# A three-stage change: keys negated and repeated on chip, encoder additions by DMA, a real part accumulated in PSUM

### What is the reference?

```python
def enc(W1, b1, g, be, W2, b2):
    h = gelu(_ln(x @ W1.T + b1, g, be))
    return (h @ W2.T + b2).reshape(Bsz, N, D)
...
ar = einsum('bhnd,bhmd->bhnm', qr, kr) + einsum('bhnd,bhmd->bhnm', qi, ki)
ai = einsum('bhnd,bhmd->bhnm', qi, kr) - einsum('bhnd,bhmd->bhnm', qr, ki)
w = softmax(sqrt(ar ** 2 + ai ** 2 + 1e-08) * HD ** (-0.5))
...
R = einsum('bnd,ned->bne', attn_r, int_Wr) - einsum('bnd,ned->bne', attn_i, int_Wi)
I = einsum('bnd,ned->bne', attn_r, int_Wi) + einsum('bnd,ned->bne', attn_i, int_Wr)
...
phase = arctan2(Ii * Rj - Ri * Ij, Ri * Rj + Ii * Ij)
f = cos(phase) * strength[..., None]
sup_r = einsum('bijd,bjd->bd', f, R)
sup_i = einsum('bijd,bjd->bd', f, I)
norm = sqrt(sum(sup_r ** 2 + sup_i ** 2) + 1e-08)
```

### What was edited?

The second form of the keys is made on chip from the first: ScalarE writes the negated half, VectorE copies the other, and the projections no longer write the negated tile. In the encoders' half 1 three of the seven pairs of additions are accumulating DMAs. In superposition ScalarE negates both halves of the imaginary operand, so that TensorE sums the real part in one bank; VectorE's subtraction and the minimum with 1.0 go; the operand is loaded into the place of its low half; the norm's root becomes a reciprocal root of ScalarE with one step of correction on VectorE.

```diff
-        BY_DMA = (0, 0)
+        BY_DMA = (0, 3)
...
-                        sp.dma_start(kk[part, half::2, 1, :], rows(c, (6, 2)[comp], half)).then_inc(q_landed[half], 16)
...
+            def negative(c):
+
+                for i, (h, _) in enumerate(HEADS):
+                    act.wait_ge(q_landed[h % 2], (c + 1) * (4 * 16))
+                    if type(c) is not int or c:
+                        act.wait_ge(pair_done, c * 4 + (i - 3))
+                    heads = slice(h, h + 3, 2)
+                    nc.scalar.activation(kk[0:64, heads, 1, :], kk[64:P, heads, 0, :], ACT.Copy, scale=-1.0).then_inc(negated, 1)
...
+            def repeat(c):
+
+                for i, (h, _) in enumerate(HEADS):
+                    dve.wait_ge(q_landed[h % 2], (c + 1) * (4 * 16))
+                    if type(c) is not int or c:
+                        dve.wait_ge(pair_done, c * 4 + (i - 3))
+                    heads = slice(h, h + 3, 2)
+                    nc.vector.tensor_copy(kk[64:P, heads, 1, :], kk[0:64, heads, 0, :]).then_inc(repeated, 1)
+
+            def last(c):
                 scores(c)
                 softmax(c)
                 values(c)
 
+            def rest(c):
+                last(c)
+                repeat(c + 1)
+
...
-                        pe.wait_ge(q_landed[heads[0] % 2], (c + 1) * (6 * 16))
-                    if type(c) is not int:
+                        pe.wait_ge(q_landed[heads[0] % 2], (c + 1) * (4 * 16))
+                    pe.wait_ge(negated, c * 4 + (i + 1))
+                    pe.wait_ge(repeated, c * 4 + (i + 1))
+                    if type(c) is not int or c:
                         pe.wait_ge(o_lo_done, c * 16 + (2 * i - 6))
...
-                    act.wait_ge(dve_out, c * 16 + (8 + DO))
-                    act.wait_ge(act_stored, c * 48 + (32 + ST))
-                    nc.scalar.activation(stage_a[:], stage_d[:], ACT.Copy, scale=-1.0).then_inc(neg_out, 1)
-                    act.wait_ge(neg_out, c + 1)
-                    act.dma_start(qkv_out[bass.ds(c, 1), 6].rearrange("a p k j -> p (a k) j"), stage_a[:]).then_inc(act_stored, 16)
...
-        a_raw = m.sb("a_raw", [P, 2, 2, DT, P])
+        a_lo = m.sb("a_lo", [P, 2, 2, DT, P], R32)
         a_hi = m.sb("a_hi", [P, 2, 2, DT, P], R32)
-        a_lo = m.sb("a_lo", [P, 2, 2, DT, P], R32)
+        neg_hi = m.sb("neg_hi", [P, 2, DT, P], R32)
+        neg_lo = m.sb("neg_lo", [P, 2, DT, P], R32)
...
-                    sp.wait_ge(a_lo_done, c * N + (n + 1))
+                    sp.wait_ge(mm_done, c * 8 + (2 * n + 2 + MM))
...
+            def negative_high(c, n):
+                act.wait_ge(a_hi_done, c * N + (n + 1))
+                nc.scalar.activation(neg_hi[:, n % 2], a_hi[:, n % 2, 1].bitcast(F32), ACT.Copy, scale=-1.0).then_inc(neg_done, 1)
+
+            def negative_low(c, n):
+                act.wait_ge(a_lo_done, c * N + (n + 1))
+                nc.scalar.activation(neg_lo[:, n % 2], a_lo[:, n % 2, 1].bitcast(F32), ACT.Copy, scale=-1.0).then_inc(neg_done, 1)
...
-                nc.scalar.activation(norm[:, 0:1], norm[:, 0:1], ACT.Sqrt, bias=norm[:, 1:2]).then_inc(norm_root, 1)
...
+                nc.scalar.activation(norm[:, 1:2], norm[:, 0:1], ACT.Abs_reciprocal_sqrt, scale=4.0).then_inc(norm_root, 1)
...
+            def row_out(c, par, n):
+                act.wait_ge(mm_done, c * 8 + (2 * n + 2 + MM))
                 if n == 0 and (type(c) is not int or c >= 2):
 
                     act.wait_ge(r_step, c * 12 + (STEP - 12))
-                nc.scalar.activation(ri[:, par, n, 1, :], banks[n % 2 * 3 + 2][:], ACT.Copy).then_inc(i_out, 1)
+                nc.scalar.activation(ri[:, par, n, 0, :], banks[2 * n][:], ACT.Copy).then_inc(r_out, 1)
+                nc.scalar.activation(ri[:, par, n, 1, :], banks[2 * n + 1][:], ACT.Copy).then_inc(i_out, 1)
 
             def unit(c, par, n, work):
-                if type(c) is not int or c or n:
-                    high_a(c + (n + 1) // N, (n + 1) % N)
-                if n == 1:
-
-
-                    work(lambda: imaginary_out(c, par, 0))
-                else:
-                    work()
-                act.wait_ge(mm_done, c * 12 + (3 * n + 2 + MM))
-                act.wait_ge(r_out, c * 4 + (n + OUT))
-                if type(c) is not int or c:
-                    act.wait_ge(inv_done, c * N + (n - 3))
-                nc.scalar.activation(part[:], banks[n % 2 * 3 + 1][:], ACT.Copy).then_inc(part_done, 1)
+                coming = (c + (n + 1) // N, (n + 1) % N)
+                ahead = type(c) is not int or c or n
+
+                def meanwhile(stage):
+                    if ahead:
+                        (high_a, negative_high, negative_low)[stage](*coming)
+                    if stage == 1 and n == 1:
+                        row_out(c, par, 0)
+
+                work(meanwhile)
                 if n:
-                    imaginary_out(c, par, n)
+                    row_out(c, par, n)
 
...
-                nc.vector.tensor_scalar(cos[:, :, 0, :], cos[:, :, 0, :], 1.0, None, ALU.min).then_inc(cos_done, 1)
...
-                nc.vector.tensor_tensor(ri[:, par, n, 0, :], banks[n % 2 * 3][:], part[:], ALU.subtract).then_inc(r_out, 1)
+                def meanwhile(stage):
+                    if stage == 1 and (type(c) is not int or c or n):
+                        low_a(c + (n + 1) // N, (n + 1) % N)
+
+                work(meanwhile)
...
-                    pe.wait_ge(r_out, c * 4 + (n - 1 + OUT))
-                    pe.wait_ge(i_out, c * 4 + (n - 1 + OUT))
-
-                    for x, terms in enumerate((((0, 0),), ((1, 1),), ((0, 1), (1, 0)))):
-                        for i, (comp, w) in enumerate(terms):
+                    pe.wait_ge(r_out, c * 4 + (n - 3 + OUT))
+                    pe.wait_ge(i_out, c * 4 + (n - 3 + OUT))
+                    real, imaginary, negative = ((a_hi[:, n % 2, 0], a_lo[:, n % 2, 0]), (a_hi[:, n % 2, 1], a_lo[:, n % 2, 1]),
+                                                 (neg_hi[:, n % 2], neg_lo[:, n % 2]))
+
+                    for to, terms in ((1, ((imaginary, 0), (real, 1))), (0, ((real, 0), (negative, 1)))):
+                        for i, ((hi, lo), w) in enumerate(terms):
+                            if to == 0 and i == 1:
+                                pe.wait_ge(neg_done, c * 8 + (2 * n + 2))
                             for k in range(DT):
-                                if first and x < 2:
-                                    pe.wait_ge(w_lo_done, DT * (2 * n + x) + k + 1)
-                                mm = product(nc, banks[n % 2 * 3 + x][:], (a_hi[:, n % 2, comp, k, :], a_lo[:, n % 2, comp, k, :]),
+                                if first and to:
+                                    pe.wait_ge(w_lo_done, DT * (2 * n + w) + k + 1)
+                                mm = product(nc, banks[2 * n + to][:], (hi[:, k, :], lo[:, k, :]),
                                              (w_hi[:, 2 * n + w, k, :], w_lo[:, 2 * n + w, k, :]),
-                                             i == 0 and k == 0, i == len(terms) - 1 and k == DT - 1)
+                                             i == 0 and k == 0, i == 1 and k == DT - 1)
                         mm.then_inc(mm_done, 1)
```

More of the change, by code:

```diff
@@ L973, in _, with chunks @@
                 load(c, True)
-        def chunks(eng, first, rest, tail=None):
+        def chunks(eng, first, rest, last):
             first(0)
-            with eng.Fori(1, CH) as c:
+            with eng.Fori(1, CH - 1) as c:
                 rest(c)
-            if tail:
-                tail()
+            last(CH - 1)
         @block.gpsimd
@@ L1035, in first @@
                 act.wait_ge(w_lo_done, 2)
+                negative(c + 1)
             def rest(c):
@@ L1040, in rest @@
                 values(c)
-            chunks(act, first, rest, lambda: outputs(CH - 1))
+                negative(c + 1)
+            def last(c):
+                magnitudes(c)
+                outputs(c - 1)
+                values(c)
+                outputs(c)
+            chunks(act, first, rest, last)
             for comp in range(2):
@@ L1102, in values, with last @@
                                                 o_hi[to, comp, h // 2, :].bitcast(F32), ALU.subtract).then_inc(o_lo_done, 1)
-            def whole(c):
+            def repeat(c):
[5 more added lines that the diff above has]
+                    nc.vector.tensor_copy(kk[64:P, heads, 1, :], kk[0:64, heads, 0, :]).then_inc(repeated, 1)
+            def last(c):
                 scores(c)
@@ L1107, in whole @@
                 values(c)
+            def rest(c):
+                last(c)
+                repeat(c + 1)
             def first(c):
+                repeat(c)
                 scores(c)
@@ L1116, in first @@
                 values(c)
-            chunks(dve, first, whole)
+                repeat(c + 1)
+            chunks(dve, first, rest, last)
         @block.tensor
@@ L1146, in values @@
```

(105 more changed lines are left out.)

57 lines of the change are left out of this document (24 added, 33 removed).

### What does the profiler show before the change?

How to read it: one execution, slowest core, us unless ns; L and a number is a source line. 1 busy time by engine, 2 the same in 40 slices (tenths; PEclk the granted TensorE clock), 3 DMA queues, 4 the chain that set the end, 5 groups by cost and what they waited for, 6 DMA issues and landing times. The chain is left out here.

```text
span 3038.0 us, 36423 instructions
## 1 busy us (share of the span) xinstructions
PE 2726.9 (90%) x13688; PEld 2218.3 (73%) x13688; DVE 1737.3 (57%) x2263; ACT 1136.9 (37%) x1614; POOL 279.4 (9%) x249
## 2 busy tenths in 40 slices
PE   7999899999999899979999993798879887878788
PEld 6888688888887688868888883576667666666666
DVE  5477766644587758442222223565546888888254
ACT  3434453224334542231112111342444455445254
POOL 1120213021301022000000000000003000002000
PEclk9999899999999899989999996898989998988899
DMA  8884469896955397463333337999942111123421
GB/s 284 212 228 155 120 169 253 282 265 151 235 209 132 95 257 232 130 242 139 150 153 138 138 148 193 221 231 217 242 160 83 42 44 51 44 100 108 146 108 41
DMA packets 207205, 497.40 MB, mean 164 GB/s; under 512 B 20530, under 2 KB 88114, under 8 KB 193012
## 3 DMA queue, kind: packets, MB, share of 16 engines
q1 hardware_dynamic: 179040, 376.05, 39.2%
q0 software_dynamic: 20848, 71.65, 12.8%
q10 hardware_dynamic: 7204, 48.24, 3.9%
HBM read 372.15 MB, written 98.57 MB: 155 GB/s over the span
## 5 line engine op out<-in xcount | busy, mean ns | idle before, releaser
L51 PE MATMUL enc_acc<-enc_b_hi,enc_w_hi 128*128 128x512 f32 x1792 | 704.7, 393 | 46.3 <-DVE enc_w_lo L574 23.8
L52 PE MATMUL enc_acc<-enc_b_lo,enc_w_hi 128*128 128x512 f32 x1792 | 701.8, 392 | 0.0
L53 PE MATMUL enc_acc<-enc_b_hi,enc_w_lo 128*128 128x512 f32 x1792 | 701.4, 391 | 0.0
L574 DVE TENSOR_TENSOR enc_w_lo<-enc_w_raw,enc_w_hi 128x1024 fp32r<-128x1024 f32 x224 | 291.2, 1300 | 386.1 <-ACT enc_w_hi L454 386.1
L454 ACT ACTIVATE enc_w_hi<-enc_w_raw 128x1024 fp32r<-128x1024 f32 x224 | 236.8, 1058 | 599.0 <-PE enc_acc L53 478.1
L51 PEld LDWEIGHTS enc_acc<-enc_b_hi,enc_w_hi 128*128 128x128 f32 x1792 | 339.1, 189 | 120.7 <-issue 38.4
L52 PEld LDWEIGHTS enc_acc<-enc_b_lo,enc_w_hi 128*128 128x128 f32 x1792 | 339.3, 189 | 71.2 <-issue 1.0
L53 PEld LDWEIGHTS enc_acc<-enc_b_hi,enc_w_lo 128*128 128x128 f32 x1792 | 339.1, 189 | 70.8
L51 PE MATMUL sup_bank<-sup_w_hi,sup_a_hi 128*128 128x512 f32 x512 | 213.0, 416 | 84.6 <-DVE sup_a_lo L1532 66.7
L51 PE MATMUL proj_acc<-proj_s_hi,proj_w_hi 128*128 128x512 f32 x512 | 200.4, 391 | 19.5 <-DVE proj_s_lo L831 19.5
L52 PE MATMUL sup_bank<-sup_w_lo,sup_a_hi 128*128 128x512 f32 x512 | 209.3, 409 | 0.0
(11 more groups left out here) (184 smaller groups left out, 4424.1 us busy)
## 6 DMA issues: line engine op xcount, KB each, us to landing
enc_w_raw<-in_w_enc SPq DMA_DIRECT2D x296, 512.0 KB, 4.4
enc_w_raw<-in_w_enc POOLq DMA_DIRECT2D x88, 512.0 KB, 7.4
qkv<-proj_stage_d SPq DMA_DIRECT2D x32, 1024.0 KB, 3.9
attn_kk<-qkv SPq DMA_DIRECT2D x64, 512.0 KB, 17.9
enc_block<-enc_block POOLq DMA_DIRECT2D x48, 512.0 KB, 12.2
qkv<-proj_stage_a ACTq DMA_DIRECT2D x24, 1024.0 KB, 3.9
proj_s_raw<-s SPq DMA_DIRECT2D x18, 1024.0 KB, 7.6
sup_a_raw<-attn SPq DMA_DIRECT2D x68, 256.0 KB, 3.2
```

Of the source, the lines that this page charges most:

```text
L51: nc.tensor.matmul(out, ah, bh, start=first, stop=False)
L52: nc.tensor.matmul(out, ah, bl, start=False, stop=False)
L53: return nc.tensor.matmul(out, al, bh, start=False, stop=last)
L574: nc.vector.tensor_tensor(w_lo[:, n % WS], in_slot(raw_index(g, p, i)), w_hi[:, n % WS].bitcast(F32), ALU.subtract).then_inc(w_lo_done, 1)
```

### What were the times without the change?

| | |
|---|---|
| median of three runs | 3038.11 us |
| the profiled execution, its own time | 3039.77 us |
| its span | 3038.0 us |
| TensorE matmul busy | 2726.9 us (90%) |
| VectorE busy | 1737.3 us (57%) |
| ScalarE busy | 1136.9 us (37%) |
| granted TensorE clock, mean | 0.947 |
| HBM read, written | 372.15 MB, 98.57 MB |

### What did the forecast say?

Attention was taken as bound by DMA traffic, superposition by VectorE's chain, with TensorE waiting on late evictions in the encoders. The sum was 3038 - 41 - 47 - 8 = 2942 us, range 2900 to 2985.

### Faster or slower?

The edit saved 3.3% of the run time.

The changed kernel takes 2937.85 us (median of four runs, 2935.12 to 2939.51), the kernel before beside it 3037.59 us. The ratio is 0.9673, with a 95% interval of 0.9656 to 0.9689: 99.7 us less.

What follows compares the result with a forecast made beforehand.

Steps and rivals of the forecast that it cites:

- 41 us in attention: Attention: about 50 of TensorE's 91 us of waiting for keys would be left, so 41 us won.
- 47 in superposition: Superposition: VectorE's chain holds the stage; taking 39.7 us of its work off saves 47 us of time.
- 8 in the encoders: Encoders: three pairs of additions leave VectorE in each of two encoders; 8 us won, with either sign possible.
- a third of the query and key loads goes: Attention: 32 loads of 512 KB dropped, 16.8 MB, or 73 us of DMA time at 231 GB/s.
- about 19 for the first load: Attention: a wait of perhaps 19 us for the first load stays after the change.
- seven waits of 4 to 5 us for VectorE's copies: Attention: VectorE copies only after sixteen subtractions, so a wait of some 4 to 5 us a chunk returns, seven times.
- its busy share of 0.84: Superposition: VectorE, busy 33.67 us of 40, keeps that share, turning 39.7 us of dropped work into 47 us.
- stays below VectorE: Superposition: ScalarE gets two small negations a unit, loses table loads, and remains less limiting than VectorE.
- The late load: Superposition: operand loads start later, but a unit of matmuls outlasts load, copy and subtraction; slower case: the 66.7 us wait doubles.
- TensorE's 22.5 us of waits for late evictions: Encoders: the wait named beside the 8 us gain; in the slower case the serial additions double it.
- The serial chain of DMA additions: Encoders: the additions moved to DMA run serially and VectorE must wait for their end, which limits the gain.
- dropping the negated tile: Projections: bound by matmuls, so they gain nothing from the dropped negation.

### Why was the prediction right in the sum and wrong in one of its steps?

**The outcome.** The change took 99.7 us off 3037.6 us; 2942 us had been forecast, from 41 us in attention, 47 in superposition and 8 in the encoders. The traces put 43.3 us into attention, 49.6 us into superposition and 10.6 us into the encoders; the other stretches are 3.2 us longer. The two large parts have different causes: in attention a third of the query and key loads is gone, in superposition work and waits of VectorE and ScalarE.

**Attention: right, with two errors that cancel.** The step was that the stage is bound by its DMA traffic, that a third of the query and key loads goes, and that a shorter wait for VectorE stays. With the parts of attention and the projections alone the kernel took 2993.5 us, 44.1 us less than before. With the dropped 16.8 MB loaded again into a tile that nothing reads, and the second form of the keys still made on chip, it took 54.4 us more than the changed kernel, and in a window of 40 us the DMA engines were busy 0.97 of the time again. That is the main cause of this half. Of 91.2 us of waits for keys I had left 50, about 19 for the first load and seven waits of 4 to 5 us for VectorE's copies; 48.2 us stayed, 28.2 for the first chunk's loads and 20.0 in seven waits of at most 3.0 us. That the sum fits is luck in part. In the chunk that I looked at (around 2015 us) TensorE went on after the first of the four copies, so the other three cost it nothing, and one takes 0.68 us.
**Superposition: right size, wrong account; this step failed.** I said that VectorE's own work sets the pace, took 39.7 us off it, divided by its busy share of 0.84 and got 47 us; and that ScalarE "stays below VectorE", so its table loads got no term. The stage did fall by 49.6 us, by luck: its matmuls took 55.4 us less from first to last, and a longer gap behind them, which had no term either, gave 6.0 us back. The minimum put back alone cost 17.2 us, and an operation as long as the subtraction 11.6 us: 28.8 us, if the two add up, not 47. The square root put back alone, which brings back two table loads a chunk, cost 18.4 us.

The error was to read one limit from a share over the whole stage. The stage walks in units, four a chunk. Three of every four are VectorE's (11.5 us, and 0.6 us longer with each of the two operations given back). The fourth, in which a chunk's norm is taken, is a chain through both engines (14.7 us): the operation added at the end of a unit left it as it was, since VectorE waits for ScalarE there, while the minimum, which stands before VectorE's steps of the norm, made it 0.6 us longer, and the two table loads made it 17.4 us. ScalarE was busy 21.62 us of 40 in a window of the kernel before, and is still on the path once a chunk. In the middle of the stage a whole chunk took 57.5 to 59.7 us before and takes 49.4 to 49.7 us now, and the three things put back one at a time cost 2.4, 1.8 and 2.6 us of these 8 to 10. The rest is in the traces only: of the 55 us between the first and the last matmul, 31.3 are work that VectorE no longer does and 23.7 are waits that it no longer has, and before the change it stood 27.3 us behind ScalarE's square of the reciprocal root, where the change puts the low half of the coming operand, with 1.9 us left. That this order brought the rest is argued, not isolated; nor was the freeing of PSUM banks tried by itself.

The Trainium skill, page "ScalarE: Activation LUTs", section "What ACT_TABLE_LOAD costs", gives a load as about 1283 ns plus about 1380 ns of drain, 2.66 us a switch. The load agrees, 1.28 us in every row; the drain does not show here: the activation behind a load starts 0.01 to 0.02 us after its end, and two switches made the unit 2.6 us longer, 1.3 us each. The measurement decides.

**The late load: harmless where I looked, not at the end.** The step was that the operand's load, which now must wait for a unit's matmuls, comes early enough, since a unit is longer than load, copy and subtraction together. Within the loop that held: TensorE's wait for the operand's low halves fell from 66.7 to 28.2 us. But the loads' queue is in order, and the last two loads of the loop, whose data no product uses, now wait for the last units' matmuls; the next product's first load stood behind them. With one of these two loads dropped and the other moved behind four pairs of the product's loads, the kernel took 2931.3 us, 6.5 us less, and the gap before the product fell from 12.7 to 7.1 us.

**Encoders: right size, wrong wait.** I counted 8 us and pointed at TensorE's 22.5 us of waits for late evictions. The stage ended 10.0 us earlier (means of six traces with the additions by DMA and of two without). The wait on evictions did not fall (22.5 to 24.7 us); the one on the weights' low halves did, from 23.8 to 15.9 us. That VectorE's freed time went to what it does next in order is my reading; these two waits account for 5.7 us, and where the rest came from stays open. The serial chain of DMA additions did not hold VectorE up much: one wait of 2.7 us in the first encoder's stretch from 300 to 400 us.

**Projections and the rest.** No gain was forecast from dropping the negated tile, and there was none (541.7 and 542.1 us). The tower became 1.9 us longer, for which I have no reason.

### What carries over to other kernels?

Ask which engine ends each kind of unit of a loop before dividing work by a busy share: an engine that is half idle over the stage can still stand on the path of one unit in four, and there a table load of 1.28 us costs all of itself. Where a stage's DMA engines are busy 0.96 of the time and its matmuls wait for loads, data that can be made on chip from what is already there was worth its copies here, as these are short and only the first of them is waited for. And when a load is made to wait for something later, look at what stands behind it in the same queue, above all where the loop ends.

### What did the runs show of the hardware?

An fp32 copy of 64 x 1024 within SBUF, from partitions 0 to 63 into 64 to 127, took VectorE 0.68 us, and ScalarE's negation the other way 1.04 us. A shift by half the partitions added nothing that shows: ScalarE's plain activation of 128 x 1024 in superposition takes 1.04 us too, and VectorE's operations on one SBUF tensor of 512 and 768 numbers take 0.43 and 0.55 us, which makes 0.68 us for 1024 by an estimate in a straight line. A switch of ScalarE's table cost 1.28 us with nothing behind it. And the granted clock in attention, in one window of 40 us, rose from 0.87 to 0.96 with the waits before a chunk's scores at 2.2 to 3.0 us instead of 6.4 to 9.7; with the loads put back, where TensorE waits twice a chunk, up to 3.0 and then 2.8 to 6.7 us, it was 0.91.
